# More dummy transposes at the start, and a bank order in three rounds for the inner steps of the first product

**Profile.** How to read it: one execution, slowest core, us unless ns; L and a number is a source line. 1 busy time by engine, 2 the same in 40 slices (tenths; PEclk the granted TensorE clock), 3 DMA queues, 4 the chain that set the end, 5 groups by cost and what they waited for, 6 DMA issues and landing times.

```text
span 376.0 us, 4374 instructions
## 1 busy us (share of the span) xinstructions
PE 362.9 (97%) x1612; PEld 300.5 (80%) x1612; DVE 251.0 (67%) x472; ACT 119.2 (32%) x188; POOL 12.5 (3%) x25
## 2 busy tenths in 40 slices
PE   8799999799999999999999999999999999999993
PEld 8668888588888887888888888888888888888882
DVE  0788798989988987967398527534555454445564
ACT  4564363232233213323633422222122212221210
POOL 1100010000000001100000000000000000000000
PEclk9899999999999999999999999999999999999998
DMA  8999999999999956200001001301111011111112
GB/s 249 309 213 305 235 255 257 274 205 247 331 249 206 185 194 228 102 14 0 28 8 50 1 2 56 112 2 56 56 58 55 12 46 56 56 58 56 56 32 82
DMA packets 73269, 46.95 MB, mean 125 GB/s; under 512 B 60320, under 2 KB 64416, under 8 KB 71456
## 3 DMA queue, kind: packets, MB, share of 16 engines
q1 hardware_dynamic: 73248, 46.67, 47.7%
HBM read 42.47 MB, written 4.19 MB: 124 GB/s over the span
## 4 chain that ended last, share of the span: by engine, by line
PE 77%; SPq 13%; DMA 5%; DVE 3%; issue 1%
PE bank L1045 15%; PE bank L1044 15%; PE bank L1043 15%; PE bank L987 10%; PE bank L984 10%; PE bank L981 10%; SPq L271 10%; DMA strip<-in_adj 4%; SPq L284 2%; DMA AT<-in_adj 1%; DVE strip L611 1%; DVE SL L678 1%; SPq L294 1%; SPq L275 1%; DVE ZL L684 0%
## 5 line engine op out<-in xcount | busy, mean ns | idle before, releaser
L1043 PE MATMUL bank<-UH,ATH 128*128 128x512 f32 x256 | 99.6, 389 | 0.0
L1044 PE MATMUL bank<-UL,ATH 128*128 128x512 f32 x256 | 99.6, 389 | 0.0
L1045 PE MATMUL bank<-UH,ATL 128*128 128x512 f32 x256 | 99.6, 389 | 0.0
L981 PE MATMUL bank<-ZH,SH 128*128 128x512 f32 x248 | 96.7, 390 | 1.5 <-ACT ZH L439 1.5
L984 PE MATMUL bank<-ZL,SH 128*128 128x512 f32 x248 | 96.7, 390 | 1.4 <-DVE ZL L684 1.4
L987 PE MATMUL bank<-ZH,SL 128*128 128x512 f32 x248 | 96.6, 389 | 0.3 <-DVE SL L678 0.3
L710 DVE TENSOR_TENSOR ATL<-AT,ATH 128x1024 fp32r<-128x1024 f32 (+2 forms) x48 | 40.3, 867 | 77.1 <-ACT ATH L467 77.1
L467 ACT ACTIVATE ATH<-AT 128x1024 fp32r<-128x1024 f32 (+2 forms) x48 | 37.1, 803 | 89.6 <-PE bank L1045 83.8
L432 ACT ACTIVATE SH<-strip 128x1024 fp32r<-128x1024 f32 (+2 forms) x48 | 37.5, 812 | 62.6 <-PE bank L987 57.3
L1044 PEld LDWEIGHTS bank<-UL,ATH 128*128 128x128 f32 x256 | 48.0, 188 | 10.1
L1043 PEld LDWEIGHTS bank<-UH,ATH 128*128 128x128 f32 x256 | 48.0, 188 | 10.1
(11 more groups left out here) (53 smaller groups left out, 163.0 us busy)
## 6 DMA issues: line engine op xcount, KB each, us to landing
AT<-in_adj SPq DMA_DIRECT2D x112, 128.0 KB, 4.0
strip<-in_adj SPq DMA_DIRECT2D x14, 1024.0 KB, 6.8
XZ<-in_x SPq DMA_DIRECT2D x18, 256.0 KB, 5.9
xr<-in_x SPq DMA_DIRECT2D x16, 256.0 KB, 2.7
out<-outr SPq DMA_DIRECT2D x16, 256.0 KB, 2.0
strip<-in_adj SPq DMA_DIRECT2D x3, 512.0 KB, 6.2
col<-in_adj SPq DMA_DIRECT2D x4, 256.0 KB, 3.7
col<-in_adj SPq DMA_DIRECT2D x1, 1024.0 KB, 9.1
```

The source lines that it names most:

```text
L981: nc.tensor.matmul(banks[b][:, :], wh, ZH[zs][:, :], start=first, stop=False)
L1043: nc.tensor.matmul(bank[:, :], wh, UH[:, k, :], start=opens and n == 0, stop=False)
L1044: nc.tensor.matmul(bank[:, :], wh, UL[:, k, :], start=False, stop=False)
L1045: last = nc.tensor.matmul(bank[:, :], wl, UH[:, k, :], start=False, stop=ends)
```

**Starting point.**

- time, median of 3: 378.08 us
- profiled execution: 377.8 us, span 376.0 us
- PE busy: 362.9 us (97%)
- PE weight loads busy: 300.5 us (80%)
- DVE busy: 251.0 us (67%)
- ACT busy: 119.2 us (32%)
- three matmuls of `step` (L981, L984, L987): 248 each, mean 389 to 390 ns
- three matmuls of the second product (L1043 to L1045): 256 each, mean 389 ns
- mean granted clock of TensorE: 0.991

**Reference program.**

```python
A_c = jax.lax.stop_gradient(A)                      # A = adj
adj = adjacent_mat((A_c + A_c.T) * 0.5)             # add the identity, scale rows and columns by degree ** -0.5
y = Coefficient2 @ adj                              # Coefficient2 = adj as given
y = y @ x
...
x = _layernorm(x + y, axis=-1)
```

**Patch.** In `step`, a step that is neither the first nor the last of its segment goes through the eight banks three times: first all matmuls of SH with ZH, then, behind the wait for ZL, all of SH with ZL, then, behind the wait for SL, all of SL with ZH. First and last steps of a segment stay as they were. Behind the last batch of tile 0's transposes stand 46 dummies, where there were 28.

```diff
@@ step(s)
                 pe.wait_ge(sh_done, nth(SH_ORDER, s))
                 pe.wait_ge(zh_done, nth(ZH_ORDER, k))
+                if not first and not stop:
+                    for b in range(8):
+                        nc.tensor.matmul(banks[b][:, :], weights(SH[slot], b), ZH[zs][:, :], start=False, stop=False)
+                    pe.wait_ge(zl_done, nth(ZL_ORDER, k))
+                    for b in range(8):
+                        nc.tensor.matmul(banks[b][:, :], weights(SH[slot], b), ZL[zs][:, :], start=False, stop=False)
+                    pe.wait_ge(sl_done, nth(SL_ORDER, s))
+                    for b in range(8):
+                        nc.tensor.matmul(banks[b][:, :], weights(SL[slot], b), ZH[zs][:, :], start=False, stop=False
+                                         ).then_inc(prod_done, 1)
+                    return
                 for b in range(8):
@@ the start
             for n in CHUNK_ORDER:
                 transpose_batch(0, n)
-                busy(2 if n != CHUNK_ORDER[-1] else 28)
+                busy(2 if n != CHUNK_ORDER[-1] else 46)
```

**Predicted.** TensorE, busy for 97% of the span, was taken as the bound, with only idle gaps and slow stretches to win; 378.08 - 0.99 (ZL, step 9) - 0.33 (SL, step 23) = 376.8 us, range 375.4 to 378.7.

**After the run.** Change in run time: -0.66%.

| | before | after |
|---|---|---|
| time, median of 19 runs each | 378.78 us (375.7 to 381.76) | 376.09 us (373.91 to 379.34) |
| ratio, 95% interval | | 0.9934 (0.9913 to 0.9955) |
| profiled execution, its span | 377.8 us, 376.0 us | 375.35 us, 373.6 us |
| PE busy | 362.9 us | 363.0 us |
| mean granted clock of the profiled execution | 0.991 | 0.998 |

The changed kernel is faster by 0.66%, about 2.5 us. Beside its own parts on one chip it was timed once more, at 0.997 (0.9946 to 0.9993); both intervals allow 0.9946 to 0.9955, 1.7 to 2.0 us.

What follows compares the result with a forecast made beforehand.

Steps and rivals of the forecast that it cites:

- The order removes two waits: Inner steps 9 and 23: the new matmul order removes TensorE's waits of 0.99 us for ZL and 0.33 us for SL.
- The dummies bring step 1 forward, and nothing of it reaches the end: Start gap: 18 more dummies keep the clock up, step 1 starts about 1.7 us earlier, the end gains nothing.
- The gain turns into a longer wait at step 9, 2.8 us: Step 9's wait for ZH, set by a transfer of x, grows from 1.07 us by 1.7 to 2.8 us.
- The clock may fall at step 9: Lengthened idle at step 9, 2.8 us, drops the clock, losing about 1.65 us; the time ends near 378.8 us.
- The likeliest case, a change within 0.5%: Whole kernel: time within 0.5% of before, chance 0.66; faster by over 0.5% had 0.24, slower by over 0.5% 0.10.

**Why the prediction was right, and where it was off.**

The main cause: the kernel is faster because TensorE no longer stands still for ZL inside step 9 of the first product. ZH and ZL are the high and the low part of the scaled x. Bank by bank, the second matmul of the step needs ZL. In three rounds, first all eight banks with ZH, then all with ZL, then all with the low part SL of the other operand, eight matmuls of 0.227 us each come ahead of the wait and cover it. With the three rounds in that one step alone the kernel took 376.99 us, a ratio of 0.9948 (0.9919 to 0.9977); with them in every inner step but that one 377.87 us, 0.9992 (0.9968 to 1.0016). ZL is DVE's work, and DVE makes it behind a 2.3 us sum over a strip of `adj`, which waits for a transfer; ZH is ready 1.5 us earlier. The chain of waits of the kernel before runs through ZL at this point (start, us, what):

```profile
60.52 6.82 DMA strip<-in_adj
67.36 2.30 DVE strip L611 x2
69.67 0.68 DVE ZL L684
70.38 0.50 PE bank L984
```

- *The order removes two waits.* Right, in place and in cause: step 9 for ZL, step 23 for SL. The size was off, and this is the term that missed: the sum took the idle time in front of the waiting matmuls, 0.99 + 0.33 = 1.32 us. From start to start the loss was 1.35 us in step 9, of which 0.11 is left, and 0.60 in step 23, so 1.84 us. In the same trace 0.39 us was newly lost at step 11, which the sum had at nothing, so 1.45 us were left, and that the sum came near this is in part luck. With the order alone the kernel took 1.7 us less (0.8 to 2.6), which cannot tell these sums apart. The wait in step 23 is not in every execution: with the dummies alone no wait for SL is listed, with the rounds in step 9 alone it is 0.76 us. That its removal gains time is not shown by a timed run.
- *The dummies bring step 1 forward, and nothing of it reaches the end.* Right as far as the timed runs resolve. The dummies alone measured 1.000 (0.9974 to 1.0025), and 73 of them in the changed kernel, which delay step 1 again, cost nothing (0.9953 against 0.997 for the changed kernel beside it). What holds the end in the trace of the kernel before, though, is not the wait for ZH at step 9, which the prediction named, but the one for ZL behind it, on the chain above. The forecast size, 1.7 us at step 1, was 1.0 in the profiles (22.31 against 23.35): the first matmuls with ZH of tile 0 themselves came 0.5 us later in that execution, at 14.26 in place of 13.76. Nor is the lower clock, which was to be avoided, there in each execution: in two of the four traces with 28 dummies it stayed at 1.00 behind the gap.
- *The gain turns into a longer wait at step 9, 2.8 us.* Not seen. The wait was 1.11 us in the changed kernel and 0.89 with the dummies alone, as x landed earlier in those executions. ACT began ZH of step 9, as soon as x had landed, at 66.94 to 67.64 us in the four traces with 46 or 73 dummies and at 68.06 to 69.16 in the four with 28. So the transfer did not stay where the prediction had it. An early step 1 does not explain it: x was late with step 1 at 22.56 us (the rounds in step 9 alone) and early with step 1 at 23.64 (73 dummies). Part of it may lie in which executions were profiled: the three with 46 dummies were on average 0.8 us faster than the medians of their kernels, but the one with 73 was 1.1 us slower than its own. The reason stays open; the timed runs of the dummies alone bound what it gains at about a microsecond.
- *The clock may fall at step 9.* Not in a trace: in all eight the granted clock is 1.00 from 30 to 366 us. The timed runs leave a question open, though. Their mean granted clock was 0.995 or more in 7 of 58 runs of the kernel before, in 5 of 12 with the dummies alone and in none of 12 with the rounds in every inner step but step 9, but in 47 of 67 runs of the four kernels with the rounds in step 9. On one chip such runs of the kernel before took 376.92 us (median of 5) and its others 378.20 (30); the changed kernel took 376.25 in such runs (8), 0.7 us less than the kernel before at a like clock. So a part of the gain may be time at the lower clock that the wait in step 9 brings on in many runs. Where in a timed run the clock fell is not on record, and the mean also takes in the idle end of the kernel; this is not shown.
- *Time and verdict.* The forecast of 376.8 us and the range of 375.4 to 378.7 hold the 376.09 us measured. The likeliest case, a change within 0.5%, was not the one measured: 0.66% (0.45% to 0.87%), about 2.5 us where the sum had 1.3. Counting the two waits from start to start adds 0.5 us of the 1.2 that are missing; the rest is no more than the two comparisons of the changed kernel differ by, as the second gave 0.3%.

**What to carry to other kernels.**

Order the matmuls of a step by when their operands are ready, all that need only the early operand first, and do it in the step whose wait is on the chain; here one step held the whole gain, within the intervals. Price such a wait from start to start, less the usual distance of two matmuls, since the idle time in a profile begins at a modelled end. Ahead of a wait that transfers set, time won on the engine was no gain here, and time lost there no cost, as far as the timed runs resolve, about 1 us.

**What the runs showed of the hardware.**

The clock does not follow the length of the idle gap alone. After gaps of 2.54 us (kernel before) and 2.95 us (all inner steps but step 9) the granted clock fell to 0.50; after 2.82 us (order alone) and 2.73 us (step 9 alone) it stayed at 1.00. In the changed kernel with 73 dummies it fell to 0.50 behind idle times of 1.28 and 0.47 us in step 1. Windows of PE in the kernel with the rounds in all inner steps but step 9 (stretch, length, busy, granted clock, DMA share, GB/s):

```profile
14.00:16.00 2.00, 1.63 (x4) 0.50 0.97 348
16.00:18.00 2.00, 2.00 (x10) 0.50 1.11 299
18.00:20.00 2.00, 2.00 (x10) 0.50 1.30 207
```

and in the kernel with the order alone:

```profile
14.00:16.00 2.00, 0.48 (x2) 1.00 0.97 282
16.00:18.00 2.00, 2.00 (x17) 1.00 0.99 337
```

0.50 is the lower of the two levels, 1.2 GHz. The Trainium skill, "TensorE: Matmul & The Clock Gate", Part 1, says that the hardware's watch on the engine's activity is free-running and does not reset when the kernel starts; the first four gaps agree with it, as like gaps ended at either level.

Executions of one kernel spread by more than the effect that was sought, 375.7 to 381.76 us in 19 runs before the change, and in the traces transfers land a microsecond earlier or later; one profile of each kernel would have put 1 us of the gain down to the dummies, which the timed runs do not bear out.
